# First tile of queries copied by ScalarE and rotated by GpSimd, with the first scores one slot ahead

### What is the reference?

```python
x = x + 0.5 * stack(layernorm(x))       # 6 layers
x = x + memory_scan(layernorm(x))
x = x + 0.5 * stack(layernorm(x))       # the same 6 layers

# one layer (dim 128, 16 heads of 64, windows of 32, float32)
q, k, v = split(shift_tokens(x) @ Wqkv)
q, k = l2norm(q) * q_scale, l2norm(k) * k_scale          # per head
q = q * cos * scale + rotate_half(q) * sin * scale
k = k * cos / scale + rotate_half(k) * sin / scale
# each window of 32 queries sees its own and the previous 32 keys
attn = softmax(where(mask, -big, 8 * q @ k.T))
x = (attn @ v) @ Wo + shift_tokens(x)
h = layernorm(shift_tokens(x)) @ W1 + b1
x = (h[:, :341] * gelu(h[:, 341:])) @ W2 + b2 + shift_tokens(x)
```

### What does the change do?

The first tile of queries (n = 0) is no longer rotated by VectorE. ScalarE copies its projection from PSUM to SBUF (`raw_out`), and GpSimd does both multiplications and the addition (`rotate_first`, with a new buffer `crossed`). `prod_done` counts six products of a stream where it counted eight. The second tile of queries is projected third, into bank_p0, and the first tile of values fourth, into bank_t. The order of a slot is new on every engine; the first scores of a stream are computed in the slot ahead of its own, ahead of the last transpose.

```diff
-FILLS = [("q", 0), ("k", 0), ("v", 0), ("q", 1), ("k", 1), ("v", 1)]
+FILLS = [("q", 0), ("k", 0), ("q", 1), ("v", 0), ("k", 1), ("v", 1)]
...
+        crossed = act_sb("crossed", [128, GROUP])
...
-        fill_bank = [bank_p[0], bank_p[1], bank_t, bank_p[0], bank_p[1], bank_p[0]]
+        fill_bank = [bank_p[0], bank_p[1], bank_p[0], bank_t, bank_p[1], bank_p[0]]
...
# TensorE, project(s, i)
-                elif i == 2:
+                elif i == 3:
                     if s % STREAMS:
                         pe.wait_ge(pt_done, count(2, s - 1, 0))
+                elif i == 2:
+                    pe.wait_ge(raw_done, s + 1)
+                    pe.wait_ge(sq_done, count(4, s, 0))
                 else:
-                    pe.wait_ge(prod_done, count(8, s, 2 * (i - 3) + 1))
+                    pe.wait_ge(prod_done, count(6, s, 2 * (i - 4) + 1))
...
# TensorE, a slot
-                    if a is not None:
-                        scores(a, 0)
                     if f is not None:
                         hidden(f)
...
                         keep_clock(pe, 6 * alone, SPARE_STACK)
+                    if p is not None:
+                        project(p, 2)
+                    if a is not None:
                         probs_T(a, 1)
                     if p is not None:
-                        project(p, 2)
                         project(p, 3)
                         project(p, 4)
...
                         keep_clock(pe, 4 * alone, SPARE_STACK)
+                        out_product(a, 1)
                     if p is not None:
                         transpose_qk(p, 0)
-                    if a is not None:
-                        out_product(a, 1)
-                    if p is not None:
                         transpose_qk(p, 1)
-                        transpose_qk(p, 2)
...
                         means(a, 1)
                         keep_clock(pe, 12 * alone, SPARE_STACK)
                     if p is not None:
+                        transpose_qk(p, 2)
+                        scores(p, 0)
                         transpose_qk(p, 3)
...
# ScalarE
+            def raw_out(s):
+
+                act.wait_ge(proj_full, count(6, s, 0))
+                wait(act, turned_T, count(4, s - 1, 0))
+                act.activation(turned[:, 0, :], fill_bank[0][:, :], ACT.Copy).then_inc(raw_done, 1)
...
# ScalarE, a slot
                         exps(a, 0)
                         probs_out(a, 0)
-                    if p is not None:
+                    if a is not None:
+                        exps(a, 1)
+                    if p is not None:
+                        raw_out(p)
                         fill(p, 0)
-                    if a is not None:
-                        exps(a, 1)
-                    if p is not None:
                         fill(p, 1)
+                        fill(p, 2)
                     if a is not None:
                         probs_out(a, 1)
                     if p is not None:
-                        fill(p, 2)
                         fill(p, 3)
+                        fill(p, 4)
+                    if a is not None:
+                        out_out(a, 0)
+                    if p is not None:
+                        norms(p, 0)
+                    if a is not None:
+                        out_out(a, 1)
+                    if p is not None:
+                        fill(p, 5)
                     if a is not None and (a + 1) % STREAMS:
                         fill_masks(a)
                     if p is not None:
-                        fill(p, 4)
-                    if a is not None:
-                        out_out(a, 0)
-                    if p is not None:
-                        norms(p, 0)
-                        fill(p, 5)
-                    if a is not None:
-                        out_out(a, 1)
-                    if p is not None:
+                        norms(p, 1)
                         qk_out(p, 0)
-                        norms(p, 1)
+                    if a is not None:
+                        ffn_square(a)
+                    if p is not None:
                         qk_out(p, 1)
                     if a is not None:
-                        ffn_square(a)
+                        ffn_deviation(a)
                     if p is not None:
                         qk_out(p, 2)
                     if a is not None:
-                        ffn_deviation(a)
                         act.preload_act_table_set("gelu_and_others")
...
# VectorE, a slot
-                    if f is not None:
-                        normalize(f)
...
                         score_maxima(a, 1)
+                        shift_scores(a, 1)
                     if f is not None:
                         ffn_out(f)
-                    if a is not None:
-                        shift_scores(a, 1)
-                    if p is not None:
-                        rotate(p, 0)
+                    if p is not None:
+                        square_sums(p, 0)
+                    if a is not None:
+                        out_sums(a, 0)
+                    if p is not None:
                         rotate(p, 1)
                     if a is not None:
-                        out_sums(a, 0)
-                    if p is not None:
-                        square_sums(p, 0)
-                    if a is not None:
                         out_norm(a, 0)
                     if p is not None:
+                        rotate(p, 2)
                         square_sums(p, 1)
-                        rotate(p, 2)
...
                     if a is not None:
                         residual(a)
+                        normalize(a)
...
# GpSimd
+            def rotate_first(s):
+
+                layer, p, j = place(s)
+                pool.wait_ge(raw_done, s + 1)
+                pool.wait_ge(rots_done, layer + 1)
+                wait(pool, turned_done, count(4, s - 1, 0))
+                swapped = turned[:, 0, :].rearrange("p (h r d) -> p h r d", h=GROUP_HEADS, r=2)[:, :, ::-1, :]
+                s_table = rots[:, p, j, 1, :].rearrange("p (r d) -> p r d", r=2).unsqueeze(1).to_broadcast([128, GROUP_HEADS, 2, HEAD_DIM // 2])
+                pool.tensor_tensor(crossed[:, :].rearrange("p (h r d) -> p h r d", h=GROUP_HEADS, r=2), swapped, s_table, ALU.mult).then_inc(halves_done, 1)
+                pool.wait_ge(halves_done, count(2, s, 0))
+                first = turned[:, 0, :].rearrange("p (h d) -> p h d", d=HEAD_DIM)
+                pool.tensor_tensor(first, first, rots[:, p, j, 0, :].unsqueeze(1).to_broadcast([128, GROUP_HEADS, HEAD_DIM]), ALU.mult).then_inc(halves_done, 1)
+                pool.wait_ge(halves_done, count(2, s, 1))
+                pool.tensor_tensor(turned[:, 0, :], turned[:, 0, :], crossed[:, :], ALU.add).then_inc(turned_done, 1)
...
# GpSimd, a slot
-                        scale_scores(a, 0)
                         scale_scores(a, 1)
...
-                        turn(p, 0)
+                        rotate_first(p)
                         turn(p, 1)
+                        turn(p, 2)
                         norm_keys(p, 0)
-                        turn(p, 2)
                         turn(p, 3)
                         norm_keys(p, 1)
+                        scale_scores(p, 0)
```

More of the change, by code:

```diff
@@ L290, in build @@
         rot_in, mask_in = sem("rot_in"), sem("mask_in")
+        raw_done, halves_done = sem("raw_done"), sem("halves_done")
         turned_done, kn_done, scaled_done, rots_done = sem("turned_done"), sem("kn_done"), sem("scaled_done"), sem("rots_done")
@@ L1084, in transpose_qk @@
                 elif n == 1:
-                    pe.wait_ge(prod_done, count(8, s, 7))
+                    pe.wait_ge(prod_done, count(6, s, 5))
                 else:
@@ L1370, in _ @@
                         probs_out(a, 0)
-                    if p is not None:
-                        fill(p, 0)
                     if a is not None:
@@ L1375, in _ @@
                     if p is not None:
+                        raw_out(p)
+                        fill(p, 0)
                         fill(p, 1)
+                        fill(p, 2)
                     if a is not None:
@@ L1379, in _ @@
                     if p is not None:
-                        fill(p, 2)
                         fill(p, 3)
-                    if a is not None and (a + 1) % STREAMS:
-                        fill_masks(a)
-                    if p is not None:
                         fill(p, 4)
@@ L1393, in _ @@
                     if p is not None:
+                        fill(p, 5)
+                    if a is not None and (a + 1) % STREAMS:
+                        fill_masks(a)
+                    if p is not None:
+                        norms(p, 1)
                         qk_out(p, 0)
-                        norms(p, 1)
-                        qk_out(p, 1)
                     if a is not None:
@@ L1399, in _ @@
                     if p is not None:
+                        qk_out(p, 1)
```

(27 more changed lines are left out.)

### What did one profiled run look like?

How to read it: one execution, slowest core, us unless ns; L and a number is a source line. 1 busy time by engine, 2 the same in 40 slices (tenths; PEclk the granted TensorE clock), 3 DMA queues, 4 the chain that set the end, 5 groups by cost and what they waited for, 6 DMA issues and landing times.

```text
span 786.9 us, 25546 instructions; the slowest of 8 cores (776.9 to 786.9 us)
## 1 busy us (share of the span) xinstructions
PE 670.2 (85%) x9009; PEld 484.8 (62%) x9009; DVE 605.9 (77%) x2656; ACT 559.1 (71%) x1724; POOL 346.7 (44%) x707
## 2 busy tenths in 40 slices
PE   5789999999998977877877877786999999999997
PEld 2466666666666656665665655653666666666666
DVE  4577777777774499999999999955677777777773
ACT  3477877787785656777777777733677887887773
POOL 2454545454546444334334334313545454545440
PEclk9999999999999955555555555558899999999999
DMA  6845444545454020100100100002335363535320
GB/s 154 210 102 138 111 135 113 140 110 137 110 137 147 1 62 2 55 28 28 56 27 29 55 28 29 1 1 74 83 102 148 106 158 92 147 99 139 80 54 8
DMA packets 48179, 67.60 MB, mean 86 GB/s; under 512 B 9770, under 2 KB 28326, under 8 KB 48052
## 3 DMA queue, kind: packets, MB, share of 16 engines
q1 hardware_dynamic: 48052, 65.98, 31.0%
HBM read 41.73 MB, written 0.26 MB: 53 GB/s over the span
## 4 chain that ended last, share of the span: by engine, by line
DVE 31%; issue 25%; PE 20%; POOL 13%; ACT 6%; SPq 2%; DMA 2%; POOLq 0%; DVEq 0%; ACTq 0%
DVE fac L563 9%; POOL turned L1618 8%; DVE poly L559 5%; PE bank_p L1078 4%; DVE res L594 4%; PE bank_t L1170 3%; POOL diff L1612 3%; DVE prod L1454 2%; PE bank_p L1093 2%; DVE poly L553 2%; DVE res L629 2%; PE bank_o L728 2%; POOL turned L1624 1%; SPq L976 1%; PE bank_m L1182 1%
## 5 line engine op out<-in xcount | busy, mean ns | idle before, releaser
L728 PE MATMUL bank_o<-terms,ones 128*128 128x28 f32 x482 | 150.8, 404 | 50.2 <-POOL terms L888 49.9
L728 PEld LDWEIGHTS bank_o<-terms,ones 128*128 128x128 f32 x482 | 120.6, 311 | 84.4 <-POOL terms L888 79.1
L1618 POOL TENSOR_TENSOR turned<-prod 128x512 f32<-128x512 f32 x96 | 120.4, 1275 | 51.4 <-DVE prod L1454 51.4
L1078 PE MATMUL bank_p<-wqkv,xs 128*128 128x512 f32 x240 | 122.8, 626 | 6.0 <-DVE prod L1454 3.3
L888 POOL TENSOR_TENSOR terms<-fac 128x12 f32<-128x12 f32 x254 | 55.5, 218 | 133.8 <-DVE fac L563 129.0
L1612 POOL TENSOR_TENSOR diff<-diff,rnorm 128x512 f32<-128x512 f32 x48 | 50.0, 1042 | 125.3 <-DVE diff L1482 125.3
L1450 DVE TENSOR_TENSOR prod<-bank_p,rots 128x512 f32<-128x512 f32 x96 | 65.7, 684 | 33.1 <-ACT sq L1292 32.8
L1624 POOL TENSOR_TENSOR turned<-turned,rnorm 128x512 f32<-128x512 f32 x48 | 50.0, 1042 | 74.1 <-ACT rnorm L1300 70.8
L770 ACT ACTIVATE res<-res 128x1 f32<-128x1 f32 x256 | 51.9, 203 | 41.2 <-DVE res L594 12.7
L1292 ACT ACTIVATE sq<-bank_p 128x512 f32<-128x512 f32 x96 | 56.9, 592 | 27.0 <-PE bank_p L1078 24.8
L1078 PEld LDWEIGHTS bank_p<-wqkv,xs 128*128 128x128 f32 x240 | 42.6, 195 | 51.6 <-issue 28.9
(11 more groups left out here) (245 smaller groups left out, 1506.2 us busy)
## 6 DMA issues: line engine op xcount, KB each, us to landing
v<-v_rows SPq DMA_DIRECT2D x360, 65.0 KB
wqkv<-in_w_qkv SPq DMA_DIRECT2D x36, 512.0 KB, 4.8
v<-gram_rows SPq DMA_DIRECT2D x14, 512.0 KB
wo<-in_w_o SPq DMA_DIRECT2D x12, 512.0 KB, 5.4
w<-in_w SPq DMA_DIRECT2D x12, 341.0 KB
scale_in<-in_scales SPq DMA_DIRECT2D x12, 128.0 KB, 3.3
w<-in_w SPq DMA_DIRECT2D x12, 128.0 KB
w<-in_w SPq DMA_DIRECT2D x12, 42.5 KB
```

Of the source, the lines that this page charges most:

```text
L728: pe.matmul(bank_o[t % 2][:, 0:ROW], (g.f2_ones if border else g.ones)[:, :], g.terms[:, t, :], start=True, stop=True).then_inc(coef_full, 1)
L1078: pe.matmul(fill_bank[i][:, :], xs[:, HALF * j:HALF * j + HALF], wqkv[:, p, at:at + GROUP], start=True, stop=True).then_inc(proj_full, 1)
L1618: pool.tensor_tensor(turned[:, n, :], prod[:, n % 2, 0, :], prod[:, n % 2, 1, :], ALU.add).then_inc(turned_done, 1)
```

### How long did it take before?

| what | value |
|---|---|
| median of 3 runs (lowest to highest) | 788.58 us (785.49 to 789.57) |
| the profiled execution's own time | 789.08 us |
| its span on the slowest core | 786.9 us |
| first stack, from about 20 us to 245 us | granted clock 0.99 |
| memory scan, 245 us to 565 us | granted clock 0.58 |
| second stack, 565 us to 787 us | granted clock 1.00 |
| a slot of the first stack, from fl (L1345) at 220.73 us to the next at 239.84 us | 19.11 us |
| busy in that slot: TensorE, VectorE, ScalarE, GpSimd | 18.03, 14.47, 15.26, 9.21 us |

### What happened to the run time?

The kernel now needs 1.3% more time.

The kernel became slower: 797.28 us (median of 4 runs, 794.67 to 802.36) against 788.3 us, a ratio of 1.0127 with a 95% interval of 1.0067 to 1.0186.

The account below looks back on a forecast made before the run. It took the latency of each slot's loop of waits through all engines as the bound: 0.6 + 0.35 us in 20 full slots, +19 us, cut to about +15 us for a gap; 803 us, 8 in 10 between 780 and 818.

Parts of the forecast that it names:

- 0.95 us into every slot: Sum over a full slot: 0.6 + 0.35 us longer, the rest cancelling, in 20 full slots of the two stacks, +19 us.
- The hidden layer 0.6 us later: End of a slot: another TensorE transpose between the second mean and the hidden layer starts the latter some 0.6 us later.
- The second scores shifted ahead of the feed-forward output, 0.35 us: VectorE shifts second scores (0.69 us) before that output, which waits 0.37 us today; next projection held about 0.35 us more.
- What VectorE saves is eaten by ScalarE: Before ScalarE's first square, second exponential and raw copy add about 1.2 us, eating VectorE's saving of 1.2 to 1.4 us.
- GpSimd has room: In each slot GpSimd takes over two multiplications of a [128, 512] tile from VectorE and has room for them.

### Why was the prediction right about the time and wrong about the cause?

**The main cause.** The kernel's loops run in slots of about 19.1 us, in which three streams are in work. The change has ScalarE copy the values of a stream about 1.4 us later in a slot, and the one queue that issues the transfers then issues the weight loads behind them 1.2 to 1.5 us later too. TensorE's next block of instructions, which comes by a transfer as well, is then late at fixed places of the program, and TensorE stands still in the middle of a group of matmuls, by up to 1.9 us. With the copies of the values held up in that queue of the old kernel, so that its weight loads came 1.1 to 1.8 us later and no engine's order changed, it took 796.89 us, a ratio of 1.0122, where the change gave 797.28 us and 1.0127. With the weight loads issued ahead of the values in the changed kernel, it took 785.31 us, 0.9965 of the old one. TensorE's waits that the profile puts down to no semaphore were 2.4 us a core before, 5.7 after, 12.0 in the delayed old kernel and 0.3 in the reordered new one. Of these sums 0.7 us after and 3.2 us in the delayed old kernel are waits for the values themselves, which the same delay makes late.

**Direction and size.** Slower was forecast, with 803 us in a range of 780 to 818; 797.28 us came. The range held it, but the forecast put 0.95 us into every slot, and that step failed: the undisturbed slot measured 19.11 us before and 19.14 us after, and the loss lies in 52 of 160 slots of 19.9 us and more, where before there were 6. That the time came out near is luck, as the loss has another source.

**The hidden layer 0.6 us later: wrong.** The forecast put 0.6 us at the end of a slot, for a transpose more between the means and the hidden layer, as nothing there was slack. The hidden layer started only 0.15 us later. The transpose that stands there in both orders began 0.07 us behind ScalarE's logarithm for the norm in the old one, where it waited for a copy of ScalarE, and 0.2 us ahead of it in the new one. The spans of two neighbouring groups of matmuls also overlap in the rows, so adding spans overstated what a further transpose costs.

**The second scores shifted ahead of the feed-forward output, 0.35 us: right in size, wrong in what it leads to.** That output came 0.49 us later: some 0.3 us for the shift, and 0.2 us because the gelus, held by ScalarE's copy ahead of its table load, started 0.48 us later. The next projection started 0.48 us later. But the slot's end did not: the forecast took a delay at one point of the loop for a longer slot.

**What VectorE saves is eaten by ScalarE: too dear.** The forecast had the second exponential and the raw copy hold the first square by 1.2 us more behind the projection. The square started 1.16 us behind the projection before and 1.69 us after, so they cost 0.53 us, as the exponential ran while ScalarE would have waited for the projection. With the late projection, VectorE's first work on the stream came 1.02 us later in the slot, and its second output norm 0.15 us later: with two multiplications fewer it won back 0.87 us, and the next slot began on time. That is where the 22 us less work on VectorE went.

**Not in the forecast: the transfers.** Nothing in it looked at the queue of transfers, though the order in which values and weights are issued hangs on ScalarE's copies, which the change moves. It looked at one undisturbed slot, and there nothing of this shows.

**Not in the forecast: GpSimd against VectorE.** "GpSimd has room" was true of its load and false of its timing. VectorE's clamp of the square sums, an operation of 128 x 16, took up to 1.20 us instead of 0.12, until GpSimd's addition ended. In the 20 full slots it took 7.8 us a core before and 16.8 after. It is not the main cause: with the loads first it still took 15.9 us and the kernel was faster than the old one. It can turn a small delay into a large one: a slot of 19.95 us had no wait of TensorE for instructions over 0.25 us, only a clamp of 1.20 us. But only 4 of the 52 long slots are of this kind. With the clamp left out, the changed kernel took 793.75 us (1.0048, 0.9999 to 1.0098) and the old one 788.27 us (0.999), and the shortest slot fell by 0.19 us in the new kernel and by 0.01 us in the old one. So the clamp's share of the loss is likely some tenths of a per cent and not settled. The Trainium skill ("SBUF — State Buffer", Who interferes with whom) says that a VectorE instruction with two SBUF inputs and a GpSimd instruction that reads SBUF share a port and the later one waits for the other's end; the clamp is such an instruction, and its row agrees.

**What stays open.** Whether the old kernel would gain as well from its loads ahead of the values was not tried. With most of the weight loads cut in both, the kernels still stand 0.3% apart (785.96 and 783.84 us), with intervals that overlap; the clamp may be behind it, and no run shows that. That the waits in the middle of a group are for a block of instructions is shown by the queue of instructions: all 59 of them after end 1.2 to 1.7 us after one of its packets has landed. When the block was asked for is in no row, so in which way the weight loads make it late is not shown. And the trace of the changed kernel is of its fastest execution (794.67 us): it shows some 5.5 of the 9.0 us.

### What carries over to other kernels?

Moving work from one engine to another moves every transfer that is issued behind its results; look at the issuing queue's rows in both parities of the loop, and issue bulk loads ahead of what waits for the current stream. A long unrolled engine program depends on the transfer engines too, so "issue" waits inside a group of equal matmuls can be a sign of loads at the wrong time; set them beside the packets of the instruction queue, and look whether a wait at the head of a group is for data instead. Judge a loop by the spread of its periods and not by its best one: here the shortest period was the same in all kernels that kept the clamp, and the loss was in the others.

### What did the runs show of the hardware that was not expected?

- A delay of 1.1 to 1.8 us in issuing the weight loads, with no arithmetic changed, cost 8.6 us of 788 (796.89 against 788.26 us), with waits of TensorE of up to 2.6 us.
- TensorE stood still for its instructions at fixed places of the program, and each of these waits over 0.25 us in the middle of a group (59 in the 20 full slots of all cores after the change, 38 before) ended 1.2 to 1.7 us after a packet of the instruction queue had landed.
- The wait can come behind the load and not within it: the DMA engines were busy at a share of 0.91 to 1.06 from 153 to 156 us, and TensorE stood from 156.5 to 158.4 us, with the share down at 0.06 between 157 and 158. The packet of instructions itself ran from 155.96 to 157.16 us, only as the load ended.
- An operation of 128 x 16 on VectorE took 0.12 or 1.20 us, by where it fell against GpSimd's work.
